# Running 25 full tiles inside the last batch's routing round, and the last stage in pieces among the tiles

## The edit

The last round's lists hold 25 tiles (`EARLY`) in place of the fill matmuls. Their rows come from the first four batches alone, cut to whole tiles for each expert; VectorE works them out in the round before (`plan0` to `plan2`), and the table of the other 46 in the last round (`plan3` to `plan6`). The tables are laid out over partitions and are turned into one row by a trip through DRAM (early) or by TensorE (late). The weights and the tile buffers move to memory that is free earlier. Batches 0 to 6 of the last stage are spread over the steps of the tiles (`FINAL_AT` and the lags after it), with loads and stores in halves; the sum of a token's two results, and five of the seven inverse roots of these batches, run on GpSimd among its scatters. The centring is done on ScalarE before the inverse root is there, and the scaling with the last addition, in one operation, on VectorE.

```diff
 DRAIN_ORDER "DVE":
+        ... m_x1_2 plan0 m_x1_3 ... m_x2_4 plan1 plan2 m_x2_5 ...

 LAST_ORDER = {
     "PE": """
-        f_pv2 f_o1 f_pv3 warm1 f_o2 warm2 f_o3 warm6 f_oT warm2 f_up warm22 f_tT warm4 f_logits warm7 f_rank
-        warm17""",
+        tile f_pv2 tile f_o1 f_pv3 tile f_o2 f_o3 tile f_oT tile f_up tile tile tile f_tT tile f_logits
+        tile tile f_rank tile tile tile tile plan tile tile tile tile tile tile tile tile tile""",
     "ACT": """
-        f_pv2 f_pv3 f_oT f_sq f_tT f_exp""",
+        tile f_pv2 tile f_pv3 tile tile f_oT tile tile f_sq tile tile f_tT tile tile tile f_exp
+        tile tile tile tile tile tile tile tile tile tile tile tile tile""",
     "DVE": """
-        f_o1 f_o2 f_o3 f_up f_ms f_logits f_route0 f_route1 f_route2 f_route3 f_at f_rank f_count""",
+        tile plan3 tile f_o1 tile f_o2 f_o3 tile tile f_up tile f_ms tile tile tile f_logits f_route0 tile
+        f_route1 f_route2 f_route3 f_at f_rank plan4 tile plan5 tile tile tile plan6 tile tile tile tile
+        tile tile tile tile tile tile""",
     "POOL": """
-        f_rs f_t0 f_t1 f_send0 f_send1 f_send2 f_send3 f_send4 f_send5 f_send6 f_send7""",
+        tile tile tile tile tile tile f_rs f_t0 f_t1 tile tile tile tile f_send0 f_send1 f_send2 tile f_send3 f_send4
+        tile f_send5 f_send6 tile f_send7 tile tile tile tile tile tile tile tile tile tile tile tile""",
...
-BRIDGE = (30, 26)
+SOON = 4
+EARLY = SOON * NE - (NE - 1)
+LATE = TILES - EARLY
+POWS = 5
+PADS_AT = 21
+FINAL_AT = [41 + 5 * b for b in range(NB - 1)]
+LOAD_AT, SUM_AT, STATS_AT, MEAN_AT, POW_AT, CENTRE_AT, OUT_AT, STORE_AT = 3, 2, 3, 4, 4, 5, 10, 21
+def tiles_before_end_of(b):
+    return EARLY + NE if b < SOON - 1 else NE * (b + 1) + NE - 1
...
         @block.sync
+            sp.wait_ge(soon_placed, 1)
+            for kind in range(2):
+                sp.dma_start(tile_table[kind].rearrange("(n o) -> n o", o=1), soon_u[0:EARLY, kind:kind + 1])\
+                    .then_inc(soon_out, 16)
+            sp.wait_ge(soon_out, 16 * 2)
+            for kind in range(2):
+                sp.dma_start(early_u[0:1, kind, 0:EARLY], tile_table[kind:kind + 1, :]).then_inc(soon_in, 16)
...
+            def load_results(b, half):
+                if half == 0:
+                    for i in range(BUFS):
+                        sp.wait_ge(y_out[i], 16 * len(range(i, tiles_before_end_of(b), BUFS)))
+                part = slice(half * NT // 2, (half + 1) * NT // 2)
+                for n in range(TOP):
+                    at = n * NTOK + b * T
+                    rows_ = result_rows[at:at + T, :].rearrange("(p t) d -> p t d", t=NT)
+                    sp.dma_start(yin[b][:, n, part, :], rows_[:, part, :]).then_inc(yin_in[b], 16)
...
+            sp.wait_ge(sent, 16 * TOP * NT * SOON)
+            for k in range(EARLY):
+                if k == PADS_AT:
+                    write_pads()
+                tile_step(k, body_of_step, read_rows)
+            sp.wait_ge(tables_done, 1)
             sp.wait_ge(pad_in, 16 * NE)
             sp.wait_ge(spare_in, 16)
             sp.wait_ge(sent, 16 * TOP * NT * NB)
+            for k in range(EARLY, TILES + 3):
+                tile_step(k, body_of_step, read_rows)
...
         @block.tensor
             def turn_rows(tile):
                 pe.wait_ge(x_in[tile.buf], 16 * (tile.turn + 1))
-                pe.wait_ge(xT_free, tile.n + (E_CREDIT - 1))
-                pe.transpose(wide[:, tile.half, T:T + P], x_rows[:, tile.buf, 0:D], idf[:, :]).then_inc(xT_full, 1)
+                pe.wait_ge(xT_free, tile.n + E_CREDIT)
+                pe.transpose(wide[:, 0, T:T + P], x_rows[:, tile.buf, 0:D], idf[:, :]).then_inc(xT_full, 1)
...
         @block.scalar
+            def centre(b, t):
+                if t == 0:
+                    act.wait_ge(final_var, b + 1)
+                nmean = (a_nb, p_m2)[b % 2]
+                act.activation(yin[b][:, 1, t, :], yin[b][:, 0, t, :], ACT.Identity, bias=nmean[:, t:t + 1])\
+                   .then_inc(final_centred, 1)
...
         @block.gpsimd
+            def add_pair(b):
+                pool.wait_ge(yin_in[b], 16 * TOP * 2)
+                pool.tensor_tensor(yin[b][:, 0, :, :], yin[b][:, 0, :, :], yin[b][:, 1, :, :], ALU.add).then_inc(pair_sum, 1)
+            def invert(b):
+                ve, rstd = ((a_ve, a_rstd), (p_ve, p_rstd))[b % 2]
+                pool.wait_ge(final_var, b + 1)
+                if b >= 2:
+                    pool.wait_ge(final_out, NT * (b - 1))
+                pool.tensor_tensor(rstd[:, :], ve[:, :], neg_half[:, :], ALU.pow).then_inc(final_pow, 1)
+            def body_of_step(s):
+                send_result(s + -1)
+                if due(s.n, 0) is not None:
+                    add_pair(due(s.n, 0))
+                b = due(s.n, POW_AT)
+                if b is not None and b < POWS:
+                    invert(b)
...
+            for k in (*early, *range(EARLY, TILES + 3)):
+                tile_step(k, body_of_step)
+            for b in range(POWS, NB):
+                if b in left(0):
+                    add_pair(b)
+                invert(b)
...
         @block.vector
+                elif part == "plan1":
+                    place_ends(0, SOON)
+                    find_tiles(SOON, 0, soon_u[:, 0:1], soon_u[:, 1:2]).then_inc(soon_placed, 1)
...
+                elif part == "plan5":
+                    place_ends(NB - 1, NB)
+                    find_tiles(NB, 1, tile_at[:, 0:1], tile_at[:, 1:2]).then_inc(tiles_placed, 1)
...
+            def finish(b):
+                rstd = stats[b % 2][3]
+                dve.wait_ge(final_pow, b + 1)
+                for t in range(NT):
+                    dve.wait_ge(final_centred, NT * b + t + 1)
+                    dve.scalar_tensor_tensor(out=x1[:, b, t, :], in0=yin[b][:, 1, t, :], scalar=rstd[:, t:t + 1],
+                                             in1=x1[:, b, t, :], op0=ALU.mult, op1=ALU.add).then_inc(final_out, 1)
```

More of the change, by code:

```diff
@@ L225, in steps @@
 def steps(stages, engine):
-    return [s for s in LISTS.get(stages, ORDER)[engine].split() if s[0] in stages or s[:4] == "warm"]
+    return [s for s in LISTS.get(stages, ORDER)[engine].split() if s[0] in stages or s[:4] in ("warm", "tile", "plan")]
 def is_max(job):
@@ L237, in jobs @@
 def jobs(stages):
-    return [s for s in steps(stages, "PE") if "_e" not in s and s[:4] != "warm"]
+    return [s for s in steps(stages, "PE") if "_e" not in s and s[:4] not in ("warm", "tile", "plan")]
 NTOK = NB * T
@@ L258, with due, left @@
 N_FIRST, N_SECOND, N_CONSTS, N_WEIGHTS, N_FILLS = 4, 6, 13, 2 + NE, 6
+ROUND = float(1 << 23)
+FINAL_AT = [41 + 5 * b for b in range(NB - 1)]
+LOAD_AT, SUM_AT, STATS_AT, MEAN_AT, POW_AT, CENTRE_AT, OUT_AT, STORE_AT = 3, 2, 3, 4, 4, 5, 10, 21
+def tiles_before_end_of(b):
+    return EARLY + NE if b < SOON - 1 else NE * (b + 1) + NE - 1
+def due(n, lag):
+    b = (n - lag - FINAL_AT[0]) // 5
+    return b if 0 <= b < NB - 1 and FINAL_AT[b] + lag == n else None
+def left(lag):
+    return [b for b in range(NB) if b == NB - 1 or FINAL_AT[b] + lag > TILES]
 KZ_WORDS = 2 * G * R * T // 2
@@ L275, in exists, with tile_step @@
         return not isinstance(self.n, int) or 0 <= self.n < TILES
[L278 to L285, removed]
+def tile_step(k, body, begin=lambda first, count: None):
+    if k in GROUPS:
+        begin(k, GROUPS[k])
+    body(Tile(0, k - 2))
 class Batch:
@@ new lines, in program @@
+        change, parts_of, sums, tile_row, tile_at, tile_soon, whole, taken, within, shares = carve(
+            a_xT[:, :], [[2, NB * NE + 1], [2, NB * NE + 1], [2], [1], [2], [2], [NE], [NE], [SOON * NE + 1],
+                         [SOON * NE]])
+        yin = [half.rearrange("p (n t d) -> p n t d", n=TOP, t=NT)
+               for flat, count in ((kz_words[:, 1, :], 4),
+                                   (q_rows[:, :, :, :, :, :].rearrange("p a t h s d -> p (a t h s d)").bitcast(F32), 2),
+                                   (qT1[:, :, :, :].rearrange("p a g t -> p (a g t)").bitcast(F32), 2))
+               for half in (flat[:, n * TOP * NT * D:(n + 1) * TOP * NT * D] for n in range(count))]
@@ L458, in program @@
+        pad_u, soon_u, early_u, late_u = (v.bitcast(U32) for v in (pad_uf, tile_soon, read_early, read_late))
         masks_in = pT[:, 0, 0, 0:3 * P].rearrange("p (n k) -> p n k", n=3)
@@ L567, in read_table, with read_tiles, y_bank @@
         def read_table(eng, table, first, count, top_value):
-            at = table[0:1, first:first + count] if isinstance(first, int) else table[0:1, bass.ds(first, count)]
             return nc.values_load_multi_w_load_instructions(
-                at, (eng.engine,), min_val=0, max_val=top_value,
+                table[0:1, first:first + count], (eng.engine,), min_val=0, max_val=top_value,
                 skip_runtime_bounds_check_because="the tables are built within these bounds")[1]
+        def read_tiles(eng, kind, first, count, top_value):
```

(146 more changed lines are left out.)

245 lines of the change are left out of this document (137 added, 108 removed).

## The program it belongs to

```python
x = x + layernorm(attn(layernorm(x)))
h = layernorm(x)                        # the second layer:
h = h + small_attention(rmsnorm(h, g1)) # 16 heads of 4
t = rmsnorm(h, g2)
probs = softmax(t @ router_w)           # 8 experts
vals, idx = top_k(probs, 2)
gate = vals / sum(vals)                 # per token, for its two experts
y_e = (silu(t @ w1[e]) * (t @ w3[e])) @ w2[e]
y = sum over the two experts of gate * y_e
x = x + layernorm(h + y)
```

## Where the time went without the edit

| what | before |
|---|---|
| time, median of 3 | 778.48 us |
| profiled execution: its own time, its span | 779.29 us, 777.3 us |
| mean granted TensorE clock | 0.95 |
| busy over the span: TensorE, VectorE, ScalarE, GpSimd | 660.4, 503.1, 396.0, 355.9 us |
| 530 to 540 us (an attention round): TensorE, VectorE busy | 8.86, 8.10 of 10 us |
| 570 to 580 us (the last round): TensorE, VectorE, GpSimd busy, granted clock | 7.94, 1.45, 2.08 of 10 us, 0.66 |
| 640 to 720 us (the tiles): TensorE, VectorE, ScalarE, GpSimd busy, granted clock | 76.93, 37.39, 47.01, 43.77 of 80 us, 1.00 |
| 750 to 760 us (the last stage): TensorE, VectorE, ScalarE, GpSimd busy | 0.00, 9.45, 4.94, 9.62 of 10 us |

### Profiler output for the unedited kernel

The page is one execution under the profiler, slowest core; times in us unless marked ns, Lnnn a source line. Parts: engine busy times, 40 slices in busy tenths (PEclk is TensorE's granted clock), DMA queues, the critical chain, the costliest instruction groups (busy, mean ns, idle before and its releaser), DMA issues.

```text
span 777.3 us, 15273 instructions
## 1 busy us (share of the span) xinstructions
PE 660.4 (85%) x4861; PEld 394.9 (51%) x4914; DVE 503.1 (65%) x1623; ACT 396.0 (51%) x792; POOL 355.9 (46%) x398
## 2 busy tenths in 40 slices
PE   7976899999899799899989988979879799999900
PEld 3434456466466456546646644545534366666600
DVE  7465866968968677786876876766715144444456
ACT  3243376566476467456646635544521265655515
POOL 4150290391582566349147351640134155555565
PEclk9999799999999999999989999999989999999955
DMA  6101001001001000000100100100025332322163
GB/s 179 43 0 28 1 1 29 1 1 31 27 1 28 29 2 21 29 8 1 35 22 1 28 30 2 29 28 2 1 87 142 71 82 77 82 76 72 51 240 94
DMA packets 38008, 33.27 MB, mean 43 GB/s; under 512 B 6384, under 2 KB 33072, under 8 KB 37920
## 3 DMA queue, kind: packets, MB, share of 16 engines
q1 hardware_dynamic: 33616, 23.39, 11.3%
q0 software_dynamic: 4320, 8.92, 3.5%
HBM read 17.09 MB, written 12.01 MB: 37 GB/s over the span
## 4 chain that ended last, share of the span: by engine, by line
PE 51%; DVE 19%; POOL 14%; issue 9%; ACT 3%; SPq 2%; DMA 2%; another core or an unknown queue 1%; DVEq 0%; POOLq 0%; ACTq 0%
PE wide L979 8%; PE small L803 6%; PE small L758 5%; DVE nmax L1268 5%; PE wide L778 5%; PE small L995 4%; PE small L790 3%; PE small L820 3%; PE small L762 2%; PE small L849 2%; PE wide L733 2%; PE wide L783 2%; PE small L986 2%; POOL k_rows L1181 2%; DVE a_st L1249 2%
## 5 line engine op out<-in xcount | busy, mean ns | idle before, releaser
L1268 DVE TENSOR_REDUCE nmax<-small 128x1 f32<-128x512 f32 (+3 forms) x352 | 217.0, 637 | 66.2 <-PE small L762 46.9
L1077 ACT ACTIVATE pT<-wide 128x1024 f32<-128x1024 f32 x160 | 159.2, 1021 | 72.0 <-PE wide L783 57.5
L758 PE MATMUL small<-kz,qT 128*128 128x256 bf16 (+3 forms) x503 | 123.1, 306 | 22.1 <-DVE nmax L1268 15.4
L1197 POOL DMA_INDIRECT token_rows<-m_row,place_u x64 | 63.0, 984 | 122.3 <-DVE place_u L1473 85.7
L778 PE MATMUL wide<-qT,kz 128*128 128x384 bf16 (+3 forms) x492 | 95.4, 306 | 9.4 <-DVE qT L1414 7.6
L1215 POOL DMA_INDIRECT result_rows<-pT,dest x71 | 68.0, 957 | 67.8 <-issue 38.4
L803 PE MATMUL small<-pT,v_pad 128*5 128x512 f32 (+3 forms) x1024 | 82.0, 461 | 5.3 <-issue 5.3
L762 PE MATMUL small<-future_sb,idb 128*128 128x128 bf16 (+2 forms) x328 | 78.1, 238 | 0.6
L979 PE MATMUL wide<-kz,pT 128*128 x142 | 74.7, 608 | 1.4 <-ACT pT L1110 1.3
L758 PEld LDWEIGHTS small<-kz,qT 128*128 128x128 bf16 x512 | 43.9, 99 | 56.1 <-DVE nmax L1268 30.0
L1528 DVE TENSOR_TENSOR pT<-pT,wide 128x256 f32<-128x256 f32 x71 | 29.9, 421 | 61.2 <-ACT pT L1116 55.3
(11 more groups left out here) (200 smaller groups left out, 1248.4 us busy)
## 6 DMA issues: line engine op xcount, KB each, us to landing
pT<-token_rows SPq DMA_DIRECT2D x71, 65.0 KB
kz<-k_all SPq DMA_DIRECT2D x32, 128.0 KB, 2.4
kz<-result_rows SPq DMA_DIRECT2D x16, 256.0 KB, 5.5
x<-L_attn_x SPq DMA_DIRECT2D x8, 256.0 KB, 3.6
kz<-L_ffn_w SPq DMA_DIRECT2D x2, 1024.0 KB, 6.9
out<-x SPq DMA_DIRECT2D x8, 256.0 KB, 2.2
result_rows<-pT,dest POOLq DMA_INDIRECT x71
token_rows<-m_row,place_u POOLq DMA_INDIRECT x64
```

The costliest lines, as they stand in the source:

```text
L758: pe.matmul(bank[:, at:at + keys], qT1[:, m.parity, g, tile * P:(tile + 1) * P], kz[:, m.parity, g, r, 0:keys], start=(r == r0), stop=Fals ...
L1077: act.activation(pT[:, g % 2, s, :], wide[:, w % 2, :], ACT.Exp, scale=SCALE_B)\
L1197: pool.indirect_dma_start(token_rows[:, :], bass.IndirectOffsetOnAxis(ap=place_u[:, n, t:t + 1], axis=0), m_row[:, n, t, :], None).then_in ...
L1268: ins = dve.tensor_reduce(nmax[:, tile, g * R + r0:g * R + r0 + heads], bank[:, 0:heads * (tile + 1) * P].rearrange("p (h k) -> p h k", h= ...
```

## A guess before measuring

GpSimd was taken as the bound: first result scatter at about 581 us plus 148 us of its work gives 729, the tail about 744, with 4 for the plans and 1 between span and time 749 us; range 733 to 766 us.

## Timing with the edit

The kernel now needs 2.6% less time.

The changed kernel takes 757.04 us (median of 4 runs, 756.01 to 760.14) against 778.32 us for the kernel before in the same comparison; the ratio is 0.9739, with a 95% interval of 0.9699 to 0.9778. By the ratio it is faster by 20 us; 749 us were predicted, with a range of 733 to 766 us.

What follows compares the result with a forecast made beforehand.

Steps and rivals of the forecast that it cites:

- the two gains that the prediction counted on: Most of the first stretch (572 to 612 us) and all but one batch of the last stage move among the tiles.
- All but one batch of the last stage is hidden, and about 15 us follow the last scatter: Kernel's end: landing 2.2 us, load 3.1, sum and root 2.8, about 7 of statistics, scaling and store; 729 to 744 us.
- The plans in the attention round before cost 4 us: VectorE's list, attention round before: some 28 small operations, about 6 us on an engine busy 8 of 10 us; charged 4.
- From the first scatter on GpSimd is the bound; it leaves 9 us after the round's start, and 148 us of its work follow: Last round and tiles: first result scatter at about 581 us, GpSimd's work 148 us, last scatter at about 729 us.
- The sum of 148 us: GpSimd from first to last result scatter: scatters 119 us, routing scatters 10, root and products 3, sums 9, roots 7.
- The step of 1.67 us a tile: Tiles: GpSimd's pace for 71 result scatters, 119 us; most idle time between scatters taken as its own issue.
- the prediction's terms: GpSimd among the tiles: 71 scatters at 1.67 us, eight routing scatters at 0.96 plus 0.30, seven sums of 1.30, five roots of 1.47.
- It would be slower if routing and tiles interlocked: Last round: in-order engines make routing steps and tiles wait for each other, no earlier 46th-last tile; 785 us, slower 0.04.
- stretch the tiles by what they save: Tiles, part of the slower case of 785 us: pieces of the last stage lengthen the tiles by their saving; slower 0.04.
- The seven sums on GpSimd cost 9 us: GpSimd's list among the tiles: seven sums of 1.30 us each, 9 us of its 148 us.

## Looking back

### Why the prediction came out right in direction and range, and 8 us low

The kernel became faster, by 2.6% (757.04 us against 778.32 us, ratio 0.9739, interval 0.9699 to 0.9778), and the main cause is that seven of eight batches of the last stage now run among the tiles. With that alone put back behind the tiles the kernel took 770.57 us, 0.996 of the kernel before, where the changed kernel took 0.974 of it: 2.2%, or 17 us. All the rest of the change brings 0.4%, or 3 us. So of the two gains that the prediction counted on, one came and most of the other was given back. That the time fell so near the forecast is in part luck, since two errors in it cancel; and the 8 us are not all the kernel's: in a later comparison, in which the kernel before took 773.09 us, the same changed kernel took 751.88 us.

*All but one batch of the last stage is hidden, and about 15 us follow the last scatter.* Right: 16.5 us follow it, where 37.0 us followed before.

*The plans in the attention round before cost 4 us.* About right. The last round started 8 us later in the profiled execution, but 4.4 of them stood there before the plan's first operation. From the first routing scatter of the round before to the start of the last round took 61.1 us in the kernel before and 63.1 to 64.7 us in five traces with the plan: 2 to 4 us. Doing 22 of its 28 operations twice made it 67.9 us, 3 to 5 us more for 4.2 us of work, so there VectorE, busy 8 of 10 us before, had hardly any room left.

*From the first scatter on GpSimd is the bound; it leaves 9 us after the round's start, and 148 us of its work follow.* This is the step that failed. The sum of 148 us came out (593.60 to 741.80 us is 148.2 us), but from two errors that cancel. The step of 1.67 us a tile, which is a little off its row too (45.3 us idle and 57.5 us busy for 60 scatters are 1.71 us), was read as GpSimd's own pace. It needs only 1.26 us; the step of 1.64 us in the kernel before was TensorE's, and of the 0.68 us of idle time marked as issue 0.38 us are beyond what it needs there, by all signs a wait for the tile. So in the second part its slack took some of the pieces: from the 25th scatter to the last took 86.1 us, where the prediction's terms give 93 us. In the first part it waited 13.7 us for VectorE's results: from the first scatter to the 25th took 62.1 us, 2.5 us a tile, where the same terms give 53 us. The first scatter left 13.5 us after the round's start and not 9. The round's steps and the tiles wait for each other in lists that every engine runs in order, and 7.7 us are one stall of TensorE's results (below). Only in the last 30 tiles, where six of the sums and five roots are added, is GpSimd the bound after all: in the changed kernel profiled again the chain of waits from 690 us to the last scatter holds only GpSimd's work and issues, and with the sums moved to VectorE three quarters of it are TensorE's matmuls.

*It would be slower if routing and tiles interlocked.* Half of this came true: a first scatter 27.6 us earlier than before became a 25th that is 5.9 us earlier (14 us counted from the round's start). With the 25 tiles put behind the routing steps, fill matmuls and all, the kernel took 762.26 us, ratio 0.9872: the interleaving is worth 1.3%, 10 us. Without the pieces only 3 us of gain are left; the plan takes 2 to 4 us back, and what takes the rest isn't shown. But the pieces did not stretch the tiles by what they save: they cost 5 to 6 us (58.3 and 60.0 us from the 41st to the last scatter in two traces, 53.6 us without pieces) and took 20.5 us off the end, measured against the kernel before.

*The seven sums on GpSimd cost 9 us.* The mechanism was right there, the size too large. Six of them stand among the last 30 tiles. With the sum on VectorE these took 54.4 us, 4 to 6 us less than the 58.3 and 60.0 us of the changed kernel, and the kernel took 749.35 us (ratio 0.9696, an interval that overlaps the changed kernel's). Letting VectorE wait for the sum two steps later removed 10 us of its waits and no time at all (0.9761 of the kernel before, against 0.974), though other waits of VectorE grew by 8.4 us there. Together with the chain on GpSimd this says that GpSimd's own time counts, not VectorE's wait for it.

Open stays whether the interleaving could be worth more than 10 us: the fill matmuls before took 27.0 us from 568 to 620 us, and no other order of the steps was tried.

### What to carry to other kernels

Read an engine's least step before calling it the bound: where it catches up, its gap is its own; where it steps in time with another engine, idle time marked as issue can be a wait. Take milestones that exist in both kernels (here the first, 25th, 41st and last scatter), since an earlier start that is gone by the 25th tile is no gain. Small dependent operations put into the list of an engine that is part of the pacing chain can cost nearly their own time (here 3 to 5 us for 22 operations of 0.2 us), whatever idle time the profile gives that engine. And measure such a cost between two milestones of one trace: the same code reached the same operation at 572 us in one execution and at 580 us in another.

### What the runs showed of the hardware that was not expected

In all six traces with the interleaved round VectorE stands still for 7.4 to 7.8 us, and ScalarE for 5 to 7 us, although the matmuls that they wait for are recorded as done. The timeline of the changed kernel:

```profile
619.88 0.61 PE L1106 MATMUL wide<-a_p_sb,a_work 128*128 x4
620.33 0.27 PE L1084 MATMUL wide<-idf,a_qkv_sb 128*128 128x128 f32 x1
...
628.46 0.35 DVE L1742 TENSOR_SCALAR k_rows<-wide,a_qkv_sb 128x128 f32<-128x128 f32 x1 [7.75 <-remote]
628.49 0.37 ACT L1220 ACTIVATE a_qkv_sb<-wide,g_sb 128x128 f32<-128x128 f32 x1 [5.05 <-remote]
```

It begins in a run of 11 scatters of GpSimd without a pause, one every 1.26 us; the last ends at 625.87 us, and 2.6 us later both engines go on:

```profile
612.29 0.95 POOL L1326 DMA_INDIRECT token_rows<-m_row,place_u  x1 [3.06 <-DVE place_u L1618]
...
624.91 0.96 POOL L1326 DMA_INDIRECT token_rows<-m_row,place_u  x1 [0.31 <-issue]
```

With the tiles behind the routing steps 1.4 us are left of it there, and a stall of 7.5 us on VectorE stands at the eight scatters of the batch before; the kernel before has one of 11.8 us at the same scatters. The coincidence is in every trace; that the scatters cause it was not tried.

A scatter's record is not its transfer: in the kernel before the last scatter has 0.96 us in its record and lands after 2.22 us. The Trainium skill, "Perfetto Trace Analysis", section "DMA Instruction — SWDGE (GPSIMD)", says that the profiler ends such a record when the last descriptor is written, not when the data has moved. These numbers agree.

The inverse root on GpSimd took 1.47 us in the last stage of before, beside a VectorE busy 9.45 of 10 us, and 1.04 us among the tiles, beside one busy 38.9 of 60 us; the sum took 1.30 and 1.27 us. With the last stage put back behind the tiles, beside a VectorE busy 9.84 of 10 us, the root took 1.31 to 1.40 us and the sum 1.31 to 1.43 us. The Trainium skill, "GPSIMD Engine Reference", section "1. Specifications", says that GpSimd shares its interfaces to on-chip memory with VectorE. The root's times agree with that, and the sum's show it less; that the sharing is the cause was not tried by itself.
